# Re-laying the last unit of a staged causal convolution, step by step, on TensorE, VectorE, ScalarE and GpSimd

**Profile.** How to read it: one execution, slowest core, us unless ns; L and a number is a source line. 1 busy time by engine, 2 the same in 40 slices (tenths; PEclk the granted TensorE clock), 3 DMA queues, 4 the chain that set the end, 5 groups by cost and what they waited for, 6 DMA issues and landing times.

```text
span 753.2 us, 16076 instructions
## 1 busy us (share of the span) xinstructions
PE 727.7 (97%) x5936; PEld 546.0 (72%) x5936; DVE 552.3 (73%) x1083; ACT 487.9 (65%) x962; POOL 421.0 (56%) x483
## 2 busy tenths in 40 slices
PE   6999999999899999999999999899999999999995
PEld 5878878888778888888888887545665566555663
DVE  4797778777778888888888888766656566665644
ACT  3445553444378887888887665466677776677753
POOL 3445554444244444444444444798888878888653
PEclk9999999999999999999999999999999999999998
DMA  8659758999899998999999996632546334442322
GB/s 297 210 182 325 262 199 281 317 323 313 261 290 265 273 267 237 277 271 262 255 253 282 299 275 210 211 57 64 106 96 129 85 98 99 106 119 57 65 56 76
DMA packets 193676, 152.69 MB, mean 203 GB/s; under 512 B 35776, under 2 KB 177216, under 8 KB 193344
## 3 DMA queue, kind: packets, MB, share of 16 engines
q1 hardware_dynamic: 191744, 146.36, 67.8%
q10 hardware_dynamic: 1856, 5.31, 2.1%
HBM read 109.45 MB, written 34.34 MB: 191 GB/s over the span
## 4 chain that ended last, share of the span: by engine, by line
PE 84%; DMA 7%; DVE 4%; ACT 2%; issue 1%; POOL 1%; SPq 0%; POOLq 0%; DVEq 0%; ACTq 0%
PE bank L474 21%; PE bank L398 21%; PE bank L454 16%; PE bank L495 10%; PE bank L411 6%; DMA toep<-filter_rows 4%; PE bank L432 3%; PE bank L433 3%; PE bank L434 3%; DMA gates<-toep 2%; DMA wi<-in_WDT 1%; DVE toep L811 1%; PE bank L511 1%; DVE wfx L846 1%; DMA xt<-in_XT 1%
## 5 line engine op out<-in xcount | busy, mean ns | idle before, releaser
L1035 POOL TENSOR_TENSOR y<-y,gate 128x512 f32<-128x512 f32 (+1 forms) x108 | 124.0, 1159 | 166.0 <-DVE y L859 151.4
L398 PE MATMUL bank<-wps,xs 128*128 128x512 f32 x768 | 183.9, 398 | 7.8 <-DVE wps L792 6.7
L454 PE MATMUL bank<-prod,ei 128*128 128x256 f32 x720 | 186.0, 381 | 0.0
L398 PEld LDWEIGHTS bank<-wps,xs 128*128 128x128 f32 x768 | 144.5, 190 | 40.0 <-POOL xs L1062 7.8
L834 DVE TENSOR_TENSOR prod<-bank,wfx 128x512 f32<-128x512 f32 x180 | 124.2, 690 | 39.2 <-PE bank L411 38.9
L1062 POOL TENSOR_TENSOR xs<-xt,xs 128x256 fp32r<-128x256 f32 x128 | 93.6, 743 | 101.5 <-ACT xs L609 101.5
L474 PE MATMUL bank<-xh,wq 128*128 128x512 f16 x384 | 145.6, 379 | 0.2
L474 PE MATMUL bank<-xl,wq 128*128 128x512 f16 x384 | 145.5, 379 | 0.0
L1054 POOL TENSOR_TENSOR hl<-hf,hh 128x512 f16<-128x512 f32 x95 | 110.6, 1168 | 53.1 <-ACT hh L673 53.1
L454 PEld LDWEIGHTS bank<-prod,ei 128*128 128x128 f32 x720 | 122.8, 190 | 11.4
L638 ACT ACTIVATE y<-bank,iscl 128x512 f32<-128x512 f32 x96 | 66.0, 687 | 83.8 <-PE bank L434 83.6
(11 more groups left out here) (81 smaller groups left out, 1219.9 us busy)
## 6 DMA issues: line engine op xcount, KB each, us to landing
toep<-filter_rows SPq DMA_DIRECT2D x43, 1024.0 KB, 8.0
gate<-gates SPq DMA_DIRECT2D x48, 512.0 KB, 4.2
xt<-in_XT SPq DMA_DIRECT2D x31, 512.0 KB, 5.5
gates<-st SPq DMA_DIRECT2D x24, 512.0 KB, 4.0
gates<-toep SPq DMA_DIRECT2D x24, 512.0 KB, 4.2
xr<-in_X SPq DMA_DIRECT2D x16, 512.0 KB, 4.7
out_x<-oo SPq DMA_DIRECT2D x15, 512.0 KB, 3.2
toep<-filter_rows SPq DMA_DIRECT2D x10, 512.0 KB, 6.2
```

Source lines behind the costliest of these rows:

```text
L398: mm = pe.matmul(b_proj[n % PBK][:, :], xs[:, n % XSS, hx, k, :], wps[:, hw, k, p * 512:(p + 1) * 512], start=(k == 0 and q == 0), stop=(k ...
L454: mm = pe.matmul(b_out[m % 2][:, half * W:(half + 1) * W], ei[:, h, e0 * P:(e0 + 1) * P], prod[:, n % 3, h, :], start=(h == 0), stop=(h == 1))
L1035: nc.gpsimd.tensor_tensor(y[:, u % NG, a:a + count, :], y[:, u % NG, a:a + count, :], gate[:, a:a + count, :], ALU.mult).then_inc(gated, 1)
```

**Starting point.**

- three runs: 754.5, 755.86, 756.57 us, median 755.86
- profiled execution: 755.02 us, span 753.2 us
- TensorE busy, granted clock: 727.7 us (97%), 0.997
- 468 to 481 us: TensorE 11.24 of 13.00, VectorE 10.30, ScalarE 6.98, GpSimd 10.57
- 481 to 493 us: TensorE 8.31 of 12.00, VectorE 8.20, ScalarE 5.47, GpSimd 8.77
- 493 to 505 us: TensorE 12.00 of 12.00
- 512 to 745 us: TensorE without a gap
- the eight transposes (L462): weight loads from 483.11, matmuls busy 1.06 us
- four aggregates (L881) behind the first statistics: 477.19 to 477.56 us
- first `add` (L240): 472.82 us, 2.88 us long
- first `norm1` (L676): 480.94 us, 2.06 us long; the last cast just ahead of it, 480.19 us, waited for `wi<-in_WDT`, in flight for 7.11 us
- second `norm1`, `xhn` behind it (L663): 490.57 us, 2.08 us; 492.68 us, 1.06 us

**Task.**

```python
xp = (jnp.einsum('btd,de->bte', X, Wp) + bp).reshape(B, T, 4, D)     # B=4, T=2048, D=256
f = (pos @ Wf + bf).reshape(T, 3, D)
y = xp[:, :, 0]
for i in range(3):
    y = causal_conv(y, f[:, i]) * xp[:, :, i + 1]     # by FFT in the reference, length 2T, cut to T
x = layernorm(X + y)
h = silu(x @ wg.T) * (x @ wu.T)                       # wg, wu: 768 x 256, wd: 256 x 768, integers / 127
x = layernorm(x + h @ wd.T)
```

**Modification.** In the last unit alone: `gather` goes from ahead of `multiply` in odd steps to behind it in even ones. The statistics of the first two blocks, four `bn_stats` and four `bn_aggr` together (steps 5 and 10), are laid out as pairs of `bn_stats` in steps 5, 7, 9, 11 and the aggregates in steps 7 and 13; `add(0)` goes ahead of the two last `apply` of unit 10; `add(1)`, `add(2)`, `root`, `norm1`, the transposes (step 10 to 13) and `low_first` (step 12 to 15) move; `gate_part(0, 0)` goes from ahead of two readouts to behind them; the casts leave out step 5; `low_x(1)` goes ahead of `product(0, 0)`; the last two weight loads are issued ahead of the last gate load.

```diff
@@ SyncE, in the loop over u, j
+                            if u == NU - 2 and j == 3:
+                                for e in range(4, 6):
+                                    sp.wait_ge(w_cast, e - 3)
+                                    load_weights(e)
                             if u < NU - NG:
                                 sp.wait_ge(sq_done, NG * NSEG + u * NSEG + 2 * j + 2)
                             else:
-                                sp.wait_ge(gated, u * NGATE + 2 * j + 3)
+                                sp.wait_ge(gated, u * NGATE + 2 * j + 3 + (u == NU - 2 and j == 3))
                             load_gate(u + 1, j)
...
-                for e in range(4, 6):
-                    sp.wait_ge(w_cast, e - 3)
-                    load_weights(e)
@@ TensorE
-                        if k == 10 and u == NU - 1:
+                        if k == 13 and u == NU - 1:
                             pe.wait_ge(id_in, 16)
                             pe.wait_ge(toep_out, NU * NQ)
                             transposes()
...
-                        if k == 14 and u == NU - 1:
-                            pe.wait_ge(w_cast, 6)
+                        if k == NA - 1 and u == NU - 1:
+                            pe.wait_ge(w_cast, 4)
                             pe.wait_ge(norm_sum, NU)
                             gate_part(0, 0)
-                        if k == NA - 1 and u == NU - 1:
                             up_part(0, 0)
                             gate_part(0, 1)
...
                                     pe.wait_ge(z_done, NU * NPAIR)
+                                    pe.wait_ge(w_cast, 6)
                                 down(k - 1)
@@ ScalarE
                 def split_first():
-                    act.wait_ge(tr_done, KT)
                     for t in range(KT):
+                        act.wait_ge(tr_done, t + 1)
                         nc.scalar.activation(xh[:, 0, :, t, :], ...)
...
-                            if 1 <= k <= 6:
-                                cast(k - 1)
-                            if k == 8:
+                            if 1 <= k <= 4 or 6 <= k <= 7:
+                                cast(k - 1 if k <= 4 else k - 2)
+                            if k == 9:
                                 norm1(0, range(NB))
-                            if k == 10:
+                            if k == 13:
                                 split_first()
-                            if k == 13:
+                            if k == 14:
                                 norm1(1, range(NB))
                                 split_x(1)
@@ VectorE
+                def first_pair(t, h):
+                    dve.wait_ge(x1_ready, t + 1)
+                    for b in (2 * h, 2 * h + 1):
+                        last = nc.vector.bn_stats(bst[:, 0, b, :], x1[:, t, b, :])
+                    if h:
+                        last.then_inc(stats, 1)
...
-                        if k >= 5 and k % 2 and u < NU:
+                        if k >= 5 and k % 2 and u < NU - 1:
                             gather(u, (k - 5) // 2)
...
                         if u == NU - 1:
-                            if k in (5, 10):
-                                stats1(k // 5 - 1, k // 5)
-                            if k == 12:
+                            if k >= 4 and k % 2 == 0:
+                                gather(u, (k - 4) // 2)
+                            if k in (5, 7):
+                                first_pair(0, (k - 5) // 2)
+                            if k in (9, 11):
+                                first_pair(1, (k - 9) // 2)
+                            if k in (7, 13):
+                                row_means(0, 1 + k // 10)
+                            if k == NA - 1:
                                 low_first()
                 for k in range(NA):
+                    if k == 0:
+                        low_x(1)
                     product(k, 0)
-                    if k + 1 < NA:
+                    if 1 <= k < NA - 1:
                         low_x(k + 1)
@@ GpSimd
-                        if k <= 1 and u >= 1:
+                        if k <= 1 and u >= 1 and u != NU - 1:
                             apply(u - 1, NPAIR - 1 + k)
...
-                        if u == NU - 1 and k in (2, 7, 12):
-                            t = k // 5
+                        if u == NU - 1 and k == 2:
+                            pool.wait_ge(gated, u * NGATE - 1)
+                            add(0)
+                            apply(u - 1, NPAIR - 1)
+                            apply(u - 1, NPAIR)
+                        if u == NU - 1 and k in (5, 12):
+                            t = 1 + k // 10
                             if t == 2:
                                 pool.wait_ge(x1n_ready, NB)
-                            pool.wait_ge(gated, u * NGATE + (t + 1) // 2 + 1)
+                            pool.wait_ge(gated, u * NGATE + 2)
                             add(t)
-                        if u == NU - 1 and k in (6, 11):
-                            root(0, k // 5)
+                        if u == NU - 1 and k in (8, 14):
+                            root(0, 1 + k // 10)
```

More of the change, by code:

```diff
@@ L875, in row_stats, with row_means @@
                     last.then_inc(stats, 1)
+                    row_means(slot, count)
+                def row_means(slot, count):
                     dve.wait_ge(stats, count)
```

**Outcome.** About level: a run takes 0.39% less time than it did.

The changed kernel took 752.91 us (median of 18 runs, 749.93 to 755.55), the kernel before 755.61 us (18 runs in the same rounds): ratio 0.9961, 95% interval 0.995 to 0.9972. It is faster by 2.9 us, 2.1 to 3.8 us by the interval.

The account below looks back on a forecast made before the run. In the last unit state and product take turns with neither engine full; TensorE bounds the feed-forward part from 512 to 745 us. 4.5 us saved, less waits of 0.3 and 0.7, leave 3.5: 755.9 - 3.5 = 752.4 us, between 750.9 and 754.4.

Parts of the forecast that it names:

- Four places hold the loop, 5.9 us in all: Last unit: waits before steps 7, 12 and 14 exceed the usual by 1.05, 1.68, 1.16 us; steps 9 to 11 take 1.98 more.
- The new layout costs 0.45 us in step 7, 0.8 us for the transposes, 0.1 us for the pairs: Last unit's steps after the change: aggregates in step 7 cost 0.45 us, transposes in step 13 0.8, all pairs 0.1.
- The first gate matmul waits 0.3 us for low_first: Behind step 14: low_first, now last, makes the first gate matmul wait about 0.3 us.
- About 0.7 us more waiting early in the feed-forward part, by the second norm1, xhn and low_x(1): Early feed-forward part: these jobs, ahead of the first product, make TensorE wait about 0.7 us more.
- Slower if the last weight cast lands late: New issue order: late cast holds norm1(0), transposes, add(2), root, first silu some 5 us each; 758 us; slower's chance 0.04.

**Why the prediction came true, and where it was off.**

The forecast was 752.4 us (750.9 to 754.4), 3.5 us off a median of 755.9; measured were 752.91 us and a ratio of 0.9961, 2.9 us off. The mechanism was the forecast one; two of its terms were off in opposite directions, the loop by 0.2 us and the head of the feed-forward part by 0.5 us, and they cancelled in part.

**Main cause.** In the last unit TensorE's `state` and VectorE's product take turns in a loop of 1.285 us, and side jobs that stood whole in it held the loop up four times. In the changed kernel it is held up twice, by 0.39 and 0.78 us. The loop from the step 0 product to the step 14 product shrank from 23.89 to 19.17 us; 1.5 us of that were given back at the head of the feed-forward part, and the first down matmul came 3.20 us earlier. From there to the end both traces have 242.3 us. This is a joint effect: with the statistics whole again the loop was 2.33 us longer; with the transposes back at step 10 the kernel took 758.15 us, slower than the one before (755.97 us in the same rounds); with the split statistics alone added to the kernel before it took 758.38 us.

**"Four places hold the loop, 5.9 us in all."** Right. They measured 1.05, 1.98, 1.68 and 1.16 us before; each is a whole job beside a product: four `bn_stats` and four `bn_aggr` (1.7 us, twice), the transposes with their wait for `norm1(0)`, and `low_first` (1.28 us) with a gather behind it. In the kernel before, that `norm1(0)` itself stood behind the last weight cast, whose transfer was in flight for 7.11 us, so a shorter loop ahead of it would only have met a longer wait: with the split statistics alone the transposes began 14.73 us behind the step 0 product, with whole ones 14.47 (with the split ones `norm1(0)` waited for `root`).

**"The new layout costs 0.45 us in step 7, 0.8 us for the transposes, 0.1 us for the pairs."** Right within 0.1 us each: 0.39, 0.78 and nothing. Two `bn_stats` (0.68 us until the next product can start) fit behind a product in a step with nothing over. The sum, 4.5 us forecast, was 4.72 us.

**A place where the reading was loose.** The forecast counted the gathers as part of the new layout. They did not move: by the source VectorE's order is the same with their lines as before, since nothing stands between the two places. The change in the gathers' lines is worth 0 us by that, without a run; what freed the even steps is that statistics and `low_first` left them.

**"The first gate matmul waits 0.3 us for low_first."** Right: 0.31 us.

**"About 0.7 us more waiting early in the feed-forward part, by the second norm1, xhn and low_x(1)."** This is the term that was too small: 1.20 us. The matmul gaps in the first block (start to start of two matmuls, less the usual 0.215 us) are 0.27, 0.50, 0.17, 0.56 and 0.27 us against 0.30 and 0.27 us before. The forecast saw the ScalarE and VectorE jobs ahead of the first product, which gave 0.77 us, but not that 0.43 us would be added at the end of the first block too. And it did not name what stands behind those jobs. `norm1` waits for GpSimd's `root`, and in the changed kernel GpSimd works from 478.04 us, when the rows of X land, all but without a gap to 491.79 us: first sum, apply, root, two applies, first sum, apply, root. With root moved ahead of the last apply (1.27 us), the state chain stayed at 19.17 us and both the first product and the first down matmul came 0.79 us earlier. That row also explains why the whole statistics cost 2.33 us of loop but only 1.08 us at the first down matmul, and 1.89 us once root was early: with a second path nearly as long, a piece of work on the first is worth only what sticks out. With whole statistics the loop was the longer path again, and root early changed nothing (40.12 and 40.14 us).

The 0.43 us at the block's end were still there with root early. No run was aimed at them, but the trace of the changed kernel shows what ended that wait: VectorE's last product of the block waited 1.95 us for GpSimd, which makes a `root` and a first sum of 2.88 us ahead of the low part that this product needs.

```profile
501.48 2.88 POOL L240 TENSOR_TENSOR x<-y,xr 128x1024 f32<-128x1024 f32 x1
```
```profile
505.61 0.69 DVE L918 SCALAR_TENSOR_TENSOR hf<-bank,sg 128x512 f32<-128x512 f32 x1 [1.95 <-POOL hl L1073]
```

From the first product to the first down matmul pass 12.83 us with root late and with root early alike, so in both GpSimd's row sets that time, and TensorE, which arrives earlier than in the kernel before, waits.

**"Slower if the last weight cast lands late."** Did not happen: the transfers of the last two casts were issued at 472.63 and 473.4 us and the last cast began at 480.14 us, ahead of `norm1(0)` at 483.77 us, which waited for `root` instead.

"Perfetto Trace Analysis", section "Optimization Strategy", of the Trainium skill says to look for the gaps of the engine that one optimizes for, and then for what blocks it there; here that reading gave 4.5 of the 4.72 us ahead of time. By the traces here, 4.72 us of gaps closed were 3.20 us earned.

**What to carry to other kernels.**

When two engines take turns in a loop, compare each side job with the free time of one turn (here 0.68 us): cut jobs that are larger to that size, and place the rest where the other engine is busy anyway. Then follow the path that feeds the work behind the loop before you book the gain, since every us beyond that path's slack is lost; and move producer and consumer together, for the split alone, with its producer where it was, cost 0.35%. Two places in the source that have nothing between them in one engine's queue are the same place.

**What the runs showed of the hardware.**

With the transposes back at step 10 TensorE waited 3.12 us, where the loop had kept the engine part-busy, and 3.3 us at a granted clock of 0.51 followed (487.1 to 490.4 us). Behind waits of 0.97 to 1.60 us in the kernel before, and one of 1.94 us with the split statistics alone, it stayed at 1.00. A gap can so cost its own length and 1.07 us more. "TensorE: Matmul & The Clock Gate", section "Part 1: The HAM clock gate", of the Trainium skill says that the gate has only two levels, 1.2 and 2.4 GHz; the windows of that trace agree (0.50 in the two full us from 488 to 490, 1.00 before and after).

VectorE's `low_x(1)` and GpSimd's `apply` held each other up where they met. `low_x(1)` took 1.23 us in the changed kernel, with GpSimd idle beside it, and 2.12 us with root early and whole statistics, under two applies that took 2.94 us together. Alone these take 1.27 and 0.72 us, so both engines lost about 0.9 us. The rows read as one waiting for the other to end, and not as both running slower: the first apply kept its 1.27 us, and only the second, begun beside `low_x(1)`, took 1.71. `low_x(1)` lost 0.89 us where 1.04 us of an apply were left at its start, 0.30 us where 0.45 were left (root early alone) and 0.26 us where 0.40 were left (statistics whole alone). The gather, which reads one of its two tensors from a TensorE bank, took its usual 0.74 us beside an apply (481.27 us in the changed kernel).

```profile
495.21 2.12 DVE L910 SCALAR_TENSOR_TENSOR xln<-x1n,xhn 128x1024 f16<-128x1024 f32 x1
```
```profile
494.98 2.94 POOL L1050 TENSOR_TENSOR y<-y,gate 128x512 f32<-128x512 f32 x2 [0.58 <-DVE y L860]
```

"GPSIMD Engine Reference", section "Key points", of the Trainium skill says that GpSimd shares its SBUF interfaces with VectorE and contends with VectorE instructions that have two SBUF inputs; `low_x` is one (x1n and xhn), and these rows agree.
